# A graph GRU on one core: weight scaling inside the turn of the weight rows, first items reordered, last item finished in halves

**Profiler page.** The page is one execution under the profiler, slowest core; times in us unless marked ns, Lnnn a source line. Parts: engine busy times, 40 slices in busy tenths (PEclk is TensorE's granted clock), DMA queues, the critical chain, the costliest instruction groups (busy, mean ns, idle before and its releaser), DMA issues.

```text
span 246.0 us, 4684 instructions
## 1 busy us (share of the span) xinstructions
PE 231.0 (94%) x1471; PEld 119.8 (49%) x1471; DVE 202.5 (82%) x417; ACT 192.5 (78%) x325; POOL 163.4 (66%) x175
## 2 busy tenths in 40 slices
PE   7789899799999999999999999999999999999981
PEld 2344454344555555545455555554554555554530
DVE  2987798979997979797979989797969777694874
ACT  2687787798988888989889898889876776875651
POOL 1856798879696868686886968686748274353322
PEclk9999999999999999999999999999999999999998
DMA  6935230473856839394857565565646542600012
GB/s 232 324 98 170 86 103 29 91 166 77 168 185 150 195 89 206 94 198 98 172 131 135 146 112 171 81 190 73 165 73 147 109 106 47 127 22 21 0 47 85
DMA packets 79017, 30.27 MB, mean 123 GB/s; under 512 B 56848, under 2 KB 69264, under 8 KB 78992
## 3 DMA queue, kind: packets, MB, share of 16 engines
q1 hardware_dynamic: 78704, 29.37, 50.8%
q10 hardware_dynamic: 288, 0.59, 0.7%
HBM read 19.47 MB, written 10.49 MB: 122 GB/s over the span
## 4 chain that ended last, share of the span: by engine, by line
PE 76%; DVE 12%; issue 5%; ACT 3%; DMA 2%; POOL 1%; POOLq 1%; DVEq 0%; ACTq 0%
PE ps_r L337 7%; PE ps_z L341 7%; PE ps_z L338 7%; PE ps_r L341 7%; PE ps_r L338 7%; PE ps_z L337 7%; PE ps_u L381 4%; PE ps_n L337 4%; PE ps_u L382 4%; PE ps_n L426 4%; PE ps_n L424 4%; PE ps_n L425 4%; PE ps_n L341 4%; PE ps_n L338 4%; PE ps_turn L434 3%
## 5 line engine op out<-in xcount | busy, mean ns | idle before, releaser
L872 POOL TENSOR_TENSOR kept<-z_sb,state 128x512 f32<-128x512 f32 x48 | 61.1, 1273 | 60.6 <-ACT z_sb L520 53.2
L534 ACT ACTIVATE ps_n<-ps_n,w_hid_sb,back_scale 128x512 f32<-128x512 f32 x48 | 36.0, 751 | 36.2 <-PE ps_n L426 36.2
L709 DVE SCALAR_TENSOR_TENSOR ps_n<-z_sb,ps_n 128x512 f32<-128x512 f32 x48 | 33.1, 689 | 31.7 <-ACT ps_n L534 31.7
L520 ACT ACTIVATE z_sb<-ps_z,gate_bias,back_scale 128x512 f32<-128x512 f32 x48 | 37.3, 777 | 1.0 <-PE ps_z L341 1.0
L878 POOL TENSOR_TENSOR parts<-state,parts 128x512 f16<-128x512 f32 x32 | 37.0, 1157 | 0.3 <-ACT parts L546 0.2
L527 ACT ACTIVATE r_sb<-ps_r,gate_bias,back_scale 128x512 f32<-128x512 f32 x48 | 37.0, 771 | 0.0
L702 DVE SCALAR_TENSOR_TENSOR ps_n<-ps_n,bhn_scaled,r_sb 128x512 f32<-128x512 f32 x48 | 36.0, 750 | 0.0
L695 DVE SCALAR_TENSOR_TENSOR u<-ps_u,u 128x512 f16<-128x512 f32 x48 | 32.7, 682 | 0.7 <-ACT u L540 0.4
L540 ACT ACTIVATE u<-ps_u 128x512 f16<-128x512 f32 x48 | 28.8, 601 | 4.5 <-PE ps_u L382 4.5
L502 ACT ACTIVATE normed<-x_all,shift,inv_std 128x128 f32<-128x128 f32 x64 | 27.7, 497 | 4.9 <-POOL shift L852 4.9
L381 PE MATMUL ps_u<-adj_one,nodes 128*128 128x128 f16 x192 | 26.6, 219 | 3.0 <-DVE nodes L741 3.0
(11 more groups left out here) (104 smaller groups left out, 539.3 us busy)
## 6 DMA issues: line engine op xcount, KB each, us to landing
bounce<-flipped SPq DMA_DIRECT2D x96, 64.0 KB, 2.3
x_all<-in_x_n SPq DMA_DIRECT2D x16, 256.0 KB, 3.5
adj_int<-in_adj SPq DMA_DIRECT2D x16, 256.0 KB, 4.1
x_turned<-in_x_f SPq DMA_DIRECT2D x16, 256.0 KB, 3.5
out_h<-result SPq DMA_DIRECT2D x16, 256.0 KB, 2.8
nodes<-bounce SPq DMA_DIRECT2D x52, 64.0 KB, 3.2
parts<-bounce SPq DMA_DIRECT2D x11, 256.0 KB, 2.9
w_in_sb<-in_w_in ACTq DMA_DIRECT2D x1, 384.0 KB, 4.4
```

What stands on the lines that cost most here:

```text
L520: act.activation(z_sb[:, n % 2, :], ps_z[n % 2][:, :], ACT.Sigmoid, bias=gate_bias[:, Z:Z + 1], scale=back_scale[:, Z:Z + 1]).then_inc(s_z, 1)
L534: act.activation(bank[:, :], bank[:, :], ACT.Tanh, bias=bias_ih[:, NN:NN + 1], scale=back_scale[:, NN:NN + 1]).then_inc(s_tanh, 1)
L709: dve.scalar_tensor_tensor(out=ps_n[n % 2][:, :], in0=z_sb[:, n % 2, :], scalar=1.0, in1=ps_n[n % 2][:, :], op0=ALU.subtract, op1=ALU.mult ...
L872: pool.tensor_tensor(kept[:, n % 2, :], z_sb[:, n % 2, :], state[:, layer - 1, g % SLOTS, :], ALU.mult).then_inc(s_kept, 1)
```

**Timings so far.**

| what | value |
|---|---|
| measured time, median of 3 (lowest to highest) | 248.41 us (248.04 to 248.57) |
| profiled execution, its own time / its span | 247.77 us / 246.0 us |
| busy: TensorE (PE), VectorE (DVE), ScalarE (ACT), GpSimd (POOL) | 231.0, 202.5, 192.5, 163.4 us |
| PE busy from 0 to 8, 8 to 13, 13 to 18 us | 6.56 of 8, 3.41 of 5, 3.97 of 5 us |
| PE busy from 18 to 58 us | 36.15 of 40 us |
| PE busy from 68 to 228 us | 160.0 of 160 us |
| PE busy from 228 to 241 us | 10.97 of 13 us |
| PE's granted clock | 0.995 of full speed |

**Task.**

```python
h = relu(layernorm(x))
A = (adj != 0)
for i in range(3):
    m = h @ weight[i]                       # per graph
    aggr = einsum('bst,bsd->btd', A, m)
    gi = aggr @ w_ih.T + b_ih;  gh = h @ w_hh.T + b_hh
    r = sigmoid(i_r + h_r); z = sigmoid(i_z + h_z)
    n = tanh(i_n + r * h_n)
    h = (1 - z) * n + z * h
out = x + h
```

**Change tried.** The two scalings of the weight rows (`scaled_input_rows` on VectorE and ScalarE, `scaled_hidden_rows` on GpSimd) are gone. VectorE multiplies the identity by the row scales, one 128x128 tile for each gate, and TensorE's turn of the rows becomes a product with that diagonal. The scale itself is computed with bit operations and has no reciprocal. ScalarE copies the folded rows out of PSUM first. The lists of the first items are reordered on all engines; GpSimd makes the 0/1 adjacency of group 1. VectorE's new state stands in the step of its fresh part. In the last item z's hidden product stands behind r's input product, and tanh, fresh part, result and store are in halves of 256 columns.

```diff
-ADJACENCY = steps_of({0: -1, 1: 0, 2: 1, 3: 3, 4: 5}, 3)
+ONE_BY_POOL = 2
+ADJACENCY = steps_of({0: -1, 1: -1, 2: 1, 3: 3, 4: 6}, 3)
...
-TURN0_AT_END = (1, 2, 3)
+TURN0_EARLY = (4,)
+N_AHEAD = [(1, g) for g in TURN0 if TURN0[g] >= 0 and g not in TURN0_EARLY]
+GATES_FIRST = {(2, 0): [R], (3, 0): [R]}
...
-FLIP = {(0, g): 7 if g == 5 else AT[1, g] - 4 for g in BOUNCED_FIRST} | {i: AT[i] + 3 for i in BOUNCED_STATES}
+FLIP = ({(0, g): 7 if g == 5 else AT[1, g] - 4 for g in BOUNCED_FIRST}
+        | {i: 6 if i == (1, 2) else AT[i] + 3 for i in BOUNCED_STATES})
...
 # TensorE
             def turn_rows(g):
-                pe.wait_ge(s_rows[g], 2)
+                pe.wait_ge(s_rows[g], 1)
+                pe.wait_ge(s_diag[g], 1)
                 for s in range(SLOTS_W):
-                    m = pe.transpose(turned_rows[g][:, s * P:(s + 1) * P], w_rows[:, g, s, :], ident[:, :])
+                    rows = w_rows[:, g, s, :] if s < LAYERS else w_hid_sb[:, g * P:(g + 1) * P]
+                    m = pe.matmul(turned_rows[g][:, s * P:(s + 1) * P], rows, w_diag[:, g, :], start=True, stop=True)
...
             def step(m, back):
                 it, b1, _, _ = back
                 if it is not None:
+                    first = GATES_FIRST.get(it, [])
+                    hidden_parts(it, first)
                     aggregate(it)
+                if m == 0:
+                    turn_rows(NN)
                 for what in at_step(TURN, m):
                     if what not in SOON:
                         turn(what)
+                for g in at_step(TURN0, m):
+                    if g in TURN0_EARLY:
+                        turn_first(g)
+                if it in N_AHEAD:
+                    input_part_n(b1)
                 if it is not None:
-                    hidden_parts(it)
-                if b1 is not None:
+                    hidden_parts(it, [g for g in (R, Z, NN) if g not in first and (g, it) != (Z, ORDER[-1])])
+                if b1 is not None and it not in N_AHEAD:
                     input_part_n(b1)
                 if it is not None:
                     input_part_r(it)
...
+                if it == ORDER[-1]:
+                    hidden_parts(it, [Z])
                 if it is not None:
                     input_part_z(it)
                 for g in at_step(TURN0, m):
-                    if g in TURN0_AT_END:
+                    if g not in TURN0_EARLY:
                         turn_first(g)
 # VectorE
+            def scale_diagonal(g):
+                dve.wait_ge(s_ident, 1)
                 dve.wait_ge(s_scale, 4)
+                dve.tensor_scalar(w_diag[:, g, :], ident[:, :], w_scale[:, g:g + 1], None, ALU.mult).then_inc(s_diag[g], 1)
...
             def step(m, back):
-                it, b1, b2, _ = back
-                if b2 is not None and it is not None:
-                    new_state(b2)
+                it, b1, _, _ = back
+                last = b1 == ORDER[-1]
                 if b1 is not None:
                     reset_part(b1)
-                if b2 is not None and it is None:
-                    new_state(b2)
+                if it in N_AHEAD:
+                    parts0(it[1])
                 if it is not None:
                     u_lo(it)
...
+                for g in at_step(TURN0, m):
+                    if g in TURN0_EARLY:
+                        parts0(g)
+                if last:
+                    kept_part(b1)
+                if b1 is not None and b1[0] == LAYERS:
+                    with_x(b1)
                 for what in at_step(TURN, m):
                     if what in SOON:
                         turned_nodes(what)
...
-                for g in at_step(TURN0, m):
-                    parts0(g)
+                if b1 is not None and not last:
+                    fresh_part(b1)
+                    new_state(b1)
+                if last:
+                    for half in range(2):
+                        last_fresh(half)
+                        last_result(half)
```

More of the change, by code:

```diff
@@ L87 @@
 TURN = {i: AT[i] + 2 if i in SOON else AT[i] + 3 for i in TURNED_STATES}
-TURN_USERS = sorted([(m, 3 if g in TURN0_AT_END else 2, (0, g)) for g, m in TURN0.items()]
-                    + [(m, 1 if i in SOON else 0, i) for i, m in TURN.items()])
+TURN_USERS = sorted([(m, 1 if g in TURN0_EARLY else 3, (0, g)) for g, m in TURN0.items()]
+                    + [(m, 2 if i in SOON else 0, i) for i, m in TURN.items()])
 TURN_USERS = [what for _, _, what in TURN_USERS]
@@ L129, in build @@
         w_hid_sb = sb("w_hid_sb", [P, GATES * P + 2 * GATES], F32)
-        w_rows = sb("w_rows", [P, GATES, SLOTS_W, P], F32)
+        w_rows = sb("w_rows", [P, GATES, LAYERS, P], F32)
+        w_diag = sb("w_diag", [P, GATES, P], F32)
         w_hi = sb("w_hi", [P, GATES, SLOTS_W, P], F16)
@@ L137, in build @@
         w_top = sb("w_top", [P, GATES], F32)
+        w_power = sb("w_power", [P, GATES], F32)
         w_unit = sb("w_unit", [P, GATES], F32)
         w_scale = sb("w_scale", [P, GATES], F32)
-        w_scale_in = sb("w_scale_in", [P, GATES], F32)
         back_scale = sb("back_scale", [P, GATES], F32)
@@ L179, in build @@
         s_top = sem("s_top")
-        s_prod, s_rows, s_wturn, s_whi, s_wlo = (
-            [sem(f"{n}{g}") for g in range(GATES)] for n in ("s_prod", "s_rows", "s_wturn", "s_whi", "s_wlo"))
+        s_prod, s_rows, s_diag, s_wturn, s_whi, s_wlo = (
+            [sem(f"{n}{g}") for g in range(GATES)]
+            for n in ("s_prod", "s_rows", "s_diag", "s_wturn", "s_whi", "s_wlo"))
         s_bn, s_mom, s_neg, s_var, s_inv, s_shift, s_normed, s_one = (
@@ L185, in build @@
             sem("s_one"))
+        s_one_pool = sem("s_one_pool")
         s_nodes0_hi, s_nodes0, s_state0, s_turn0 = sem("s_nodes0_hi"), sem("s_nodes0"), sem("s_state0"), sem("s_turn0")
@@ L241, in turned16, with half_of, wait_one @@
             return ps_turn[:, :].bitcast(F16)[:, c * N + b * P:c * N + (b + 1) * P]
+        def half_of(half):
+            return slice(half * N // 2, (half + 1) * N // 2)
+        def wait_one(eng, g):
+            if g < 0:
+                return
+            if g < ONE_BY_POOL:
+                eng.wait_ge(s_one_pool, g + 1)
+            else:
+                eng.wait_ge(s_one, g - ONE_BY_POOL + 1)
         def each(step):
@@ L275, in load_adj @@
             def load_adj(g):
-                wait_before(sp, s_one, g - SLOTS + 1)
+                wait_one(sp, g - SLOTS)
                 sp.dma_start(adj_int[:, g % SLOTS, :], adj[:, g, :]).then_inc(s_adj[g % SLOTS], 16)
@@ L306, in store @@
             def store(g):
-                sp.wait_ge(s_state, done(LAYERS, g))
-                sp.dma_start(out[:, g, :], result[:, g % SLOTS, :]).then_inc(s_store[g % SLOTS], 16)
+                for i, cols in enumerate([slice(0, N)] if g < GROUPS - 1 else [half_of(0), half_of(1)]):
+                    sp.wait_ge(s_state, done(LAYERS, g) + i)
+                    sp.dma_start(out[:, g, cols], result[:, g % SLOTS, cols]).then_inc(s_store[g % SLOTS], 16)
             def step(m, back):
@@ L328, in _ @@
             for i in range(SLOTS):
-                sp.wait_ge(s_store[i], GROUPS // SLOTS * 16)
+                sp.wait_ge(s_store[i], (GROUPS // SLOTS + (i == (GROUPS - 1) % SLOTS)) * 16)
         @block.tensor
@@ L337, in product @@
                 pe.matmul(bank, wh, hi, start=first, stop=False)
-                pe.matmul(bank, wh, lo, start=False, stop=False)
                 if first_use:
                     pe.wait_ge(s_wlo[gate], 1)
+                    pe.matmul(bank, wl, hi, start=False, stop=False)
+                    if gate == R:
+                        wait_parts0(pe, 0)
+                    return pe.matmul(bank, wh, lo, start=False, stop=last)
+                pe.matmul(bank, wh, lo, start=False, stop=False)
                 return pe.matmul(bank, wl, hi, start=False, stop=last)
@@ L354, in setup @@
                 keep_running(8)
+                pe.wait_ge(s_whid, 16)
+                turn_rows(R)
                 pe.wait_ge(s_ident, 1)
@@ L357, in setup @@
                 pe.wait_ge(s_ident16, 1)
-                for g in (R, Z, NN):
-                    turn_rows(g)
+                turn_rows(Z)
             def turn_rows(g):
-                pe.wait_ge(s_rows[g], 2)
+                pe.wait_ge(s_rows[g], 1)
+                pe.wait_ge(s_diag[g], 1)
                 for s in range(SLOTS_W):
-                    m = pe.transpose(turned_rows[g][:, s * P:(s + 1) * P], w_rows[:, g, s, :], ident[:, :])
+                    rows = w_rows[:, g, s, :] if s < LAYERS else w_hid_sb[:, g * P:(g + 1) * P]
+                    m = pe.matmul(turned_rows[g][:, s * P:(s + 1) * P], rows, w_diag[:, g, :], start=True, stop=True)
                 m.then_inc(s_wturn[g], 1)
@@ L371, in aggregate @@
                     pe.wait_ge(s_nodes0, g + 1)
-                    pe.wait_ge(s_one, g + 1)
+                    wait_one(pe, g)
                 elif (layer - 1, g) in TURNED_STATES:
```

(120 more changed lines are left out.)

**Estimate beforehand.** TensorE runs without a gap from about 60 to 228 us, so gains come only from start, first eight items and tail: 1.2 + 2.5 + 0.9 = 4.6 us, giving 243.8 us, range 241.8 to 246.0 us.

**After the run.** Run time went up by 1.8%.

The change made the kernel slower: 253.22 us median of four runs (252.19 to 256.41) against 248.49 us before, ratio 1.0181 with a 95% interval of 1.0131 to 1.0231. The four runs spread with their mean granted clock (0.997 and 0.996 at 252.2 us, 0.982 at 254.2, 0.977 at 256.4); the last of these counts as slow and is left out of the ratio. The profiled execution took 252.23 us, its span is 250.4 us (246.0 before), and its clock 0.997.

A forecast was written before the change was run, and what follows sets the result against it.

The forecast's parts named there:

- First items: TensorE's waits on VectorE in the first eight items: reordered lists fill them, at most 5 us, counted as 2.5 us gain.
- at most 5 us: First items: copies ahead of the fresh part and n or r products in the waits; upper limit of the gain.
- the late parts of group 3: First items: VectorE's parts of group 3 come behind a new state and reset part; item 4's turn waits; no size.
- the later flip: First items: flip of the first layer's group 2 a step later, its round trip then on the path; in the 249.5 us case.
- slower case of 249.5 us: First items at VectorE's pace: late group 3 parts, later flip and GpSimd's slow adjacency together; chance of slower 0.04.
- The 3.0 us for node copies: First items: TensorE's waits for node copies on VectorE, one of them 1.7 us, to be removed by copying ahead.
- VectorE's load: First items: VectorE busy all 5.00 us from 33 to 38, work hardly less; its pace the strongest way to slower.
- Start: Before the first aggregation: GpSimd's 2.14 us scaling of hidden rows leaves the path; 1.2 us of it counted as gain.
- End: Tail, 2.36 us in series from tanh to the end of the result: 0.9 us gain from halves, smaller store, r's product.
- The halves: Tail: tanh of the second half runs under the fresh part of the first; about 0.6 us gain.
- r's earlier product: Tail: r's product moved earlier; together with the smaller last store 0.3 us gain.
- the reset of the last item: Tail: it now stands behind the result of the item before, which holds r's gain down; no size of its own.

**Why the prediction was wrong.**

The prediction was 243.8 us with a 0.93 chance of a faster kernel; it measured 253.22 against 248.49.

**Main cause.** Three placements in the reordered lists of the first items put an operation that TensorE needs soon behind one that is late: GpSimd's low half of a state behind the low nodes of group 4 (turn held 2.6 us), VectorE's parts of group 3 behind a new state and a reset part (turn held 1.8 us), and the flip of a group and an adjacency one step later (items 7 and 8 held 1.1 and 1.9 us). With these three put back and all else of the change kept, the kernel took 246.39 us against 248.62, and 5.61 us less than the change in profiled executions of the same start. With all lists of the first items put back it took 248.15 against 248.06. Put back one by one, the three shortened the stretch from item 0 to item 9 by 1.7 (the parts), 1.4 (GpSimd, 3.1 without what a fall of the clock took in that execution) and 2.2 us (flip and adjacency), against 5.6 for all together.

**First items: 2.5 us of gain forecast, 5 us of loss measured.** The step that failed is the count of the new lists as filled waits: "at most 5 us", halved for a busy VectorE and for parts of group 3 that come late. The waits aimed at did go, but the operations moved behind others brought new ones, and these the prediction did not price one by one. It named the late parts of group 3 without a size (the turn was held 1.8 us), left the later flip to a slower case of 249.5 us (it held item 8 for 1.9 us; slower had a chance of 0.04), and did not see GpSimd's new order (2.6 us). This largest one could be read from the trace before. There GpSimd finished the state's low half at 44.10 us for a turn at 44.16, and the low nodes could not start before 44.42, when ScalarE had their high half. Exchanging the two makes the low half end at 44.42 + 1.16 + 1.16 = 46.7 us, 2.6 us late, which is what was measured.

The count was too high for the lists as a whole, too. The 3.0 us for node copies were put into the first items, but two of the four waits, 1.0 us, stand before items 46 and 47 of the kernel before:

```profile
229.20 0.23 PE L381 MATMUL ps_u<-adj_one,nodes 128*128 128x128 f16 x1 [0.50 <-DVE nodes L741]
...
234.65 0.23 PE L381 MATMUL ps_u<-adj_one,nodes 128*128 128x128 f16 x1 [0.49 <-DVE nodes L741]
```

And with the three places put back the stretch from item 1 to item 9 took 42.90 us against 43.62 before, a gain of 0.72 us. TensorE's waits in it came to 3.4 us where they were 3.7: 1.1 us for GpSimd's low nodes and 2.3 us for five operations of VectorE. Most of the filled waits came back as others.

**VectorE's load**, which the prediction named as the strongest way to a slower time, did not make the loss. In the change VectorE idled 2.8 of 5 us from 43 to 48 us while the turn waited for GpSimd. It showed where the flip and the adjacency were put back: TensorE then waited 0.8 us in item 8 for a result of VectorE. How much of the 2.3 us above is its load and how much the order of its list, no run shows.

**Start: 1.2 us of gain forecast, between a gain of 0.5 and a loss of 0.4 measured.** The mechanism was right, in that the 2.14 us of GpSimd's scaling left the path. The term that was missing is the turn itself. As a float32 product with a diagonal it takes TensorE 0.89 us for a gate (12.21 to 13.10 us) where the transpose took 0.46 (11.05 to 11.51 before), about 1.3 us more for the three gates. The Trainium skill (Perfetto Trace Analysis, Transposes) asks that a transpose be done as a transpose and not as a plain matmul; the trace agrees, with 0.89 against 0.46 us. Item 1 began 0.36 and 0.51 us earlier than before in two executions with this start and the new lists whose first weight products took 1.56 us as before, and 0.40 later in two where those products took 2.09 and 2.29 us. With the lists of before and products of 1.56 us it began 0.35 us later, so that the gain at item 1 comes from the new lists and the start alone brought none.

**End: 0.9 us forecast, 0.84 us measured, by other terms.** The lag falls from 5.24 us at item 45 to 4.4 at the end of the span. Of this, 0.70 us falls before item 47, where the node copies now precede the fresh part: these are the two waits of 0.50 and 0.49 us shown above, which the prediction had counted in the first items. Only 0.14 us comes from the last item, and 0.37 us from item 45 on in the run with the lists of before and the new last item. The halves were to win 0.6 us and won 0.09: from tanh to the end of the result it takes 2.27 us, 2.36 before, as each operation on a half takes VectorE 0.42 us where a whole one took 0.69. From there to the end of the span it takes 2.2 us, 2.6 before, which fits the smaller last store. r's earlier product brought nothing: the reset of the last item starts behind the result before it, as the prediction said, 5.04 us after the item's first product (4.73 before). That the total came out near the forecast is luck.

**What to carry to other kernels.**

When an operation is moved ahead in an engine's fixed list, price what it pushes back: take from the trace the time at which each input of the moved operation is ready and the time at which the operation behind it is needed. An operation that waits for another engine does not fill a gap, it hands its wait on to everything behind it. A reorder of many places is best undone place by place on the chip: here three of them hid a gain of 0.9% under a loss of 1.8%.

**What the runs showed of the hardware.**

A long wait can be followed by a fall of the clock, and so cost a second time. With GpSimd's order put back alone, TensorE stood idle for 2.12 us before item 8, and 0.9 us after the item's start the granted clock fell to 0.50, the lower of the two levels (1.2 GHz). Timeline and windows of that run:

```profile
58.48 0.23 PE L412 MATMUL ps_u<-adj_one,nodes 128*128 128x128 f16 x1 [2.12 <-DMA nodes<-bounce]
...
59.38 0.63 PE L360 MATMUL ps_r<-parts,w_hi 128*128 128x512 f16 x1
59.80 0.63 PE L367 MATMUL ps_r<-parts,w_hi 128*128 128x512 f16 x1
...
62.79 0.38 PE L368 MATMUL ps_n<-parts,w_lo 128*128 128x512 f16 x1
```

```profile
60.00:62.00 2.00, 2.00 (x7) 0.65 (x5) 0.94 (x3) 1.40 (x3) 1.59 (x2) 0.50 0.39 80
```

A product starts every 0.43 us there, in place of 0.22, and item 8 takes 6.47 us where the change took 4.79: 1.68 us. Waits of 2.60 and 1.92 us in the profile of the change had no such end. Over all executions the falls go with the long waits: the mean clock was below 0.992 in 14 of 24 executions of the change and of the three kernels with one place put back, and in none of 43 of the kernel before, the one with its lists and the one with the three places put back, whose first items have no wait of over 1.7 us. Which wait a fall follows, only the one profile shows. The Trainium skill (TensorE: Matmul & The Clock Gate, Part 1) says that the clock has two levels, set by how busy the engine has lately been; the trace agrees, with 1.00 and 0.50 in its windows.

The start varies from execution to execution. In the profile of the change and in that of the three places put back the first weight products took 2.09 and 2.29 us, and item 0 began at 13.10 us; in the three runs with one place put back, whose start is the same code, they took 1.56 to 1.70 us and item 0 began at 12.19 to 12.56. The record of the granted clock reads 1.00 there in each, but the pace says otherwise. Up to 3.98 us the weight loads of the warm-up products of 512 columns stand 0.43 us apart in every profile, which is the pace at 0.50 above. With the three places put back two weight loads of the first weight products stand 0.64 us apart (5.96 and 6.60 us), where the two products of the same size behind them start 0.32 us apart:

```profile
5.25 2.29 PE L379 MATMUL ps_n<-w_in_sb 128*128 128x384 f32 x4
7.38 0.81 PE L379 MATMUL ps_r<-w_in_sb 128*128 128x384 f32 x2
```

So by their pace these products began at the lower level of the clock, and in the executions with 1.56 us they did not; why the clock rose later there stays open. A difference of half a microsecond between two single profiles of such a start is no finding.

The round trip through DRAM took 8.7 us from the end of the flip (53.80) to the start of item 8 (62.48), although the median landings on the page after add up to 5.7 us (2.5 for a write, 3.2 for a read): four writes and four reads are issued one after another, the reads over 3.12 us, and the queue issues two other loads between them (55.65 to 56.59 us).

An adjacency of one group took VectorE 0.39 to 0.42 us in some steps and 1.30 us beside GpSimd's low nodes (54.35 to 55.50 us). In the kernel before it took 0.93 us beside them (44.42 to 45.58 us). The Trainium skill (SBUF — State Buffer, SBUF: two separate sides) says that GpSimd and certain VectorE instructions (those in a two-port mode, and those with two SBUF inputs while GpSimd reads SBUF) share a pair of ports that one of them holds for its whole instruction. The trace agrees for the adjacency: both times it ended 0.29 us after GpSimd's low nodes, though it had started at different points of them.
